# State-space layer on one Trainium2 core: two states in place of three stepped on GpSimd in the last two chunks

## The chip, the cores and the metric

The kernel runs on one core of one Trainium2 chip. The metric is the device time of one execution in microseconds (us); lower is better. TensorE is called PE below (PEld is its weight load), VectorE DVE, ScalarE ACT, GpSimd POOL and SyncE SP, as in the rows of the profile.

## The reference, cut to what matters

The program is a four-block vision tower on 32 images of 17 tokens (544 token columns, 256 features). The change lies in the mixer of the second block, a state-space layer with 512 inner channels and 16 states for each channel:

```
x_ssm, res = split(x @ W_in.T)                       # 512 channels each
x_conv = silu(depthwise_conv4(x_ssm) + conv_b)
delta  = softplus(x_conv);  A = -exp(A_log)          # A: 512 x 16
A_d = exp(delta[..., None] * A);  Bx = x_conv * x_conv
h_t = A_d[t] * h_{t-1} + Bx[t]                       # over the 17 tokens, each channel and state by itself
y_ssm[t] = x_conv[t] * sum over the 16 states of h_t
out = (y_ssm * silu(res) + D * x_conv) @ W_out.T
```

What follows it is a second block's feed-forward part (eight dense experts) and two more blocks; they are not touched.

## The kernel before, in words

The 512 channels are four chunks c = 0 to 3 of 128 partitions, and one state of one chunk is a plane of 128 partitions by 544 columns (32 images of 17 tokens). There are 64 planes. A plane is made in one of two ways, and `STEPPED = (3, 3)` (L37) says how many of the 16 states of a chunk go the second way: its first number is for the chunks 0 and 1, its second for the chunks 2 and 3. `SCANNED` (L38) is the rest, thirteen in every chunk, and `SCAN0` (L39) where each chunk's scanned planes begin in the one sequence of scans k = 0 to 51 (chunk 3 has k = 39 to 51).

Scanned planes. ACT writes the decay exp(A delta) of plane k into one of two pairs of PSUM banks (`decay`, L1263), DVE runs one `tensor_tensor_scan` over the 544 columns from PSUM and `bx` into one of eight ring slots (L1746), and PE adds the plane to its chunk's sum with four half-width multiplications by an identity (`plane_sum`, recorded under the helper's line L456, four records a plane). ACT must wait for scan k - 2 before it overwrites the banks, and DVE must wait for the sum of plane k - 8 before it overwrites a slot.

Stepped planes. ACT writes the decays straight to SBUF (`decay_stepped`, L1270), two of them after each of the scanned decays n = 2, 3, 4 of chunk 0 (for the pair of chunks 0 and 1) and of chunk 1 (for the pair of chunks 2 and 3). POOL then steps through the tokens for both chunks of a pair at once: one copy (L1069) and, for each of the 16 later tokens, a multiplication (L1071) and an addition (L1072), every one waiting for the one ahead of it. Each of these instructions covers 2 x 32 columns for each stepped state, so 128 x 192 with three.

The order of PE is written out by hand: the scanned sums of chunks 0 and 1, the stepped sums of both, then what follows here.

```
scanned_sums(2, range(SCANNED[2]))               # L674
scanned_sums(3, range(5))
stepped_sums(2, SCANNED[2])                      # waits for POOL (m_hp); then releases gate_y(2)
stepped_sums(3, 5)
scanned_sums(3, range(5, 9), STEPPED[1])
pe.wait_ge(sem("m_t1"), 3);  pe.wait_ge(sem("m_y"), 2)
project_out(0, range(4))
scanned_sums(3, range(9, 11), STEPPED[1])
project_out(1, range(4))
scanned_sums(3, range(11, SCANNED[3]), STEPPED[1])
pe.wait_ge(sem("m_y"), 3)
project_out(2, range(4))                         # L686, then the rest of the projection
```

The order of DVE is that of the scans, with the gating of a finished chunk (`gate_y`, L1733, L1735, L1736) put in after scan n = 3 of chunk 2 (for chunk 0), n = 6 of chunk 2 (for chunk 1), n = 8 of chunk 3 (for chunk 2) and after the last scan and the last sum (for chunk 3). `project_out` is recorded under L665. After the projection DVE adds to the residual (L1561) and the norm of the next part begins. The layer issues no DMA.

Of the kernel before, what the change touches and what calls it, by code (L numbers as in the profile page):

```python
# [33 lines left out]
ROT = 32  # L34
INNER = 4
STATE = 16
STEPPED = (3, 3)  # L37
SCANNED = [STATE - STEPPED[c // 2] for c in range(INNER)]  # L38
SCAN0 = [sum(SCANNED[:c]) for c in range(INNER + 1)]  # L39
RINGS = 8  # L40
# [75 lines left out]
def build(nc, dram, out, stop=99):  # L116
    CONST, const_np = constants()
    ctx = ExitStack()
    with ctx:
        sems = {}  # L120

        def sem(name):
            if name not in sems:
                sems[name] = ctx.enter_context(nc.semaphore(name))
            return sems[name]
# [53 lines left out]
        def carve(region, start, sizes):  # L179

            got = []
            for dims in sizes:
                n = int(np.prod(dims))
                v = region[:, start:start + n]
                if len(dims) == 2:
                    v = v.rearrange("p (a b) -> p a b", a=dims[0])
                if len(dims) == 3:
                    v = v.rearrange("p (a b c) -> p a b c", a=dims[0], b=dims[1])
                got.append(v)
                start += n  # L190
            return got, start
# [26 lines left out]

        PAIR = [2 * n * TOK for n in STEPPED]
        (cv, xc, delta, bx, sres, hs_ring, st0, st1), mend = carve(  # L220
# [233 lines left out]
        def _(pe):  # L454
# [151 lines left out]
            if stop >= 3:  # L606
# [27 lines left out]
                def plane_sum(c, plane, n):  # L634

                    for s in range(2):
                        last = mm(PS[:, 4 + 2 * (c % 2) + s, 0:HALF], ident if c < 2 else half_ident, half(plane, s),
                                  n == 0, n == STATE - 1)
                    return last

                def scanned_sums(c, planes, shift=0):

                    for n in planes:
                        k = SCAN0[c] + n
                        if n == 0 and c < 2:
                            pe.wait_ge(sem("m_res"), 1 + c)
                        if n == 0 and c >= 2:
                            pe.wait_ge(sem("m_t1"), c - 1)
                        pe.wait_ge(sem("m_hs"), k + 1)
                        plane_sum(c, hs_ring[:, k % RINGS, :], n + shift).then_inc(sem("m_sum"), 1)  # L650

                def stepped_sums(c, first):

                    g = c // 2
                    pe.wait_ge(sem("m_hp"), g + 1)
                    for n in range(STEPPED[g]):
                        last = plane_sum(c, stepped[g][:, 2 * n + c % 2, :], first + n)
                    if c < INNER - 1:
                        last.then_inc(sem("m_y_ps"), 1)

                def project_out(c, tiles):

                    for i in tiles:
                        o = PS[:N[i], 4 + i // 2, D * (i % 2):D * (i % 2) + D] if i < 4 else PS[:N[i], 0, 0:D]
                        last = nc.tensor.matmul(o, cv[:, c, T0[i]:T0[i] + N[i]], w_out[:, c, :], start=c == 0 and i % 2 == 0,  # L665
                                                stop=c == INNER - 1, skip_group_check=True)
                        if c == INNER - 1:
                            last.then_inc(sem("sum_ps"), 1)
# [8 lines left out]
                stepped_sums(3, 5)  # L677
                scanned_sums(3, range(5, 9), STEPPED[1])
                pe.wait_ge(sem("m_t1"), 3)
                pe.wait_ge(sem("m_y"), 2)  # L680
# [5 lines that stand above are left out]
# [1442 lines left out]
```

## Time and profile before

| what | us |
|---|---|
| median of 3 runs | 836.2 (835.3 to 836.37) |
| the profiled execution, its own time | 835.69 |
| span of the profiled execution | 833.9 |
| PE busy, share of the span | 763.6, 92% |
| DVE, ACT, POOL busy | 472.3, 374.0, 317.3 |
| mean granted PE clock | 0.947 of full speed |

The profiled execution has 1.79 us around its span. The layer lies between about 110 and 217 us of the span, and its scans between 132.5 and 206.6 us. A timeline row gives the start in the span, the length, the engine, the line and the number of instructions merged into it; in brackets stands how long the engine had been idle and what ended that. The length of a merged row runs from the first start to the last end.

### The profile page before, as it was taken

How to read it: one execution, taken by the hardware profiler on the slowest of the kernel's cores; microseconds unless marked ns; L12 is line 12 of the kernel's file. 1: busy time of each engine (PE TensorE's matmuls, PEld its weight loads, DVE VectorE, ACT ScalarE, POOL GpSimd, SP SyncE). 2: the span in 40 equal slices, each digit the busy share in tenths (PEclk: the TensorE clock that was granted, in tenths of full speed). 3: DMA queues.
4: the chain of work that ended last, by engine and by line, in shares of the span. 5: the costliest groups of instructions: out<-in, count | busy, mean ns of one | idle time of the engine just before them, and what ended most of it. 6: DMA issues, size and time to landing. Idle time of an engine off the chain costs nothing.

```text
span 833.9 us, 15870 instructions
## 1 busy us (share of the span) xinstructions
PE 763.6 (92%) x6403; PEld 672.6 (81%) x6403; DVE 472.3 (57%) x953; ACT 374.0 (45%) x844; POOL 317.3 (38%) x280
## 2 busy tenths in 40 slices
PE   6888896999999999999998899989999999999557
PEld 5675774577799999999995677789999999997345
DVE  0271678999572332333346866465655656554875
ACT  0231249644265666666512399545445444423120
POOL 0430012993264444444212743344354453302540
PEclk9896998999899999999998999999999999999659
DMA  9700040000005342221041000103223222000000
GB/s 339 259 1 1 1 202 1 0 1 0 1 1 209 125 178 92 101 96 58 1 182 45 1 2 3 58 1 130 77 84 121 101 76 77 2 1 1 4 4 28
DMA packets 13287, 55.53 MB, mean 67 GB/s; under 512 B 2752, under 2 KB 4498, under 8 KB 9246
## 3 DMA queue, kind: packets, MB, share of 16 engines
q1 hardware_dynamic: 13214, 54.51, 17.6%
q8 instruction: 51, 0.84, 0.4%
q14 instruction: 22, 0.18, 0.1%
HBM read 53.93 MB, written 0.58 MB: 65 GB/s over the span
## 4 chain that ended last, share of the span: by engine, by line
PE 73%; DVE 11%; POOL 7%; ACT 4%; issue 2%; DMA 2%; SPq 0%; DVEq 0%; POOLq 0%; ACTq 0%
PE PS L456 69%; POOL bc L1072 4%; POOL bc L1071 2%; PE PS L823 1%; DMA ring<-ws_dram 1%; PE PS L665 1%; PE PS L473 1%; DVE st L1461 1%; DVE xn L1482 1%; POOL rstd L1026 1%; DVE bc L1977 1%; ACT xT L1168 1%; DVE bc L1971 1%; DVE h L1561 1%; DVE bc L1967 1%
## 5 line engine op out<-in xcount | busy, mean ns | idle before, releaser
L456 PE MATMUL PS<-bc_r 128*128 128x272 f32 (+1 forms) x1608 | 313.8, 290 | 2.5 <-DVE w_in L1902 1.5
L456 PEld LDWEIGHTS PS<-bc_r 128*128 128x128 f32 (+1 forms) x1608 | 257.1, 189 | 4.2 <-issue 1.7
L456 PE MATMUL PS<-bc_r,ring_r 128*128 128x272 f32 x784 | 225.7, 290 | 0.0
L456 PE MATMUL PS<-bc 32*32 32x68 f32 (+11 forms) x1966 | 138.3, 309 | 29.9 <-DVE bc L1994 12.2
L456 PEld LDWEIGHTS PS<-bc_r,ring_r 128*128 128x128 f32 x784 | 148.9, 190 | 0.0
L456 PEld LDWEIGHTS PS<-bc 32*32 32x32 f32 (+8 forms) x1966 | 95.1, 148 | 65.3 <-issue 16.8
L1084 POOL TENSOR_TENSOR ring_r<-ring,bc_r 128x512 fp32r<-128x512 f32 x64 | 86.7, 1358 | 97.4 <-ACT bc_r L1295 94.6
L1112 POOL TENSOR_TENSOR ring_r<-ring,bc_r 128x768 fp32r<-128x768 f32 x44 | 82.1, 1867 | 102.2 <-ACT bc_r L1384 98.7
L1785 DVE TENSOR_TENSOR bc_r<-w_in,bc_r 128x544 fp32r<-128x544 f32 x64 | 47.4, 742 | 118.8 <-ACT bc_r L1317 118.5
L456 PE MATMUL PS<-ring_r,bc_r 128*128 128x272 f32 x512 | 100.5, 291 | 2.3 <-ACT bc_r L1317 1.5
L1902 DVE TENSOR_TENSOR w_in<-w_in,PS 128x272 f32<-128x272 f32 x88 | 38.5, 438 | 82.1 <-ACT w_in L1408 81.9
L1026 POOL TENSOR_TENSOR rstd<-var,cst 119x3 f32<-119x3 f32 (+3 forms) x16 | 14.2, 900 | 184.1 <-DVE var L1468 155.2
L456 PEld LDWEIGHTS PS<-ring_r,bc_r 128*128 128x128 f32 x512 | 81.9, 191 | 2.9 <-issue 2.8
L1316 ACT ACTIVATE w_in<-PS,w_b 128x544 f32<-128x544 f32 x64 | 45.8, 716 | 73.2 <-PE PS L456 73.2
L1408 ACT ACTIVATE w_in<-PS 128x272 f32<-128x272 f32 x88 | 34.9, 397 | 95.7 <-PE PS L456 94.0
L456 PE MATMUL PS<-ring_r 128*128 128x272 f32 x256 | 74.7, 292 | 0.0
L1909 DVE TENSOR_TENSOR bc_r<-w_in,bc_r 128x272 fp32r<-128x272 f32 x88 | 74.3, 844 | 0.1
L1746 DVE TENSOR_TENSOR_SCAN bc<-PS,bc 128x544 f32<-128x544 f32 x52 | 62.6, 1266 | 2.7 <-ACT PS L1263 2.7
L456 PE MATMUL PS<-bc,cst 128*128 128x272 f32 (+4 forms) x170 | 42.0, 412 | 10.8 <-DVE bc L1724 7.1
L456 PEld LDWEIGHTS PS<-ring_r 128*128 128x128 f32 x256 | 48.9, 191 | 0.0
L1263 ACT ACTIVATE PS<-bc,m_small 128x512 f32<-128x512 f32 x52 | 35.6, 689 | 28.6 <-DVE bc L1746 28.6
L1295 ACT ACTIVATE bc_r<-ring 128x512 fp32r<-128x512 f32 x64 | 39.9, 630 | 18.3 <-PE PS L665 13.2
(257 smaller groups left out, 1044.5 us busy)
## 6 DMA issues: line engine op xcount, KB each, us to landing
ring<-ws_dram SPq DMA_DIRECT2D x11, 1536.0 KB, 6.5
ring<-ws_dram SPq DMA_DIRECT2D x16, 1024.0 KB, 4.9
bc<-w_cat_dram SPq DMA_DIRECT2D x1, 3080.0 KB, 13.8
bc<-weight_row SPq DMA_DIRECT2D x8, 272.0 KB, 5.4
bc<-w_o_dram SPq DMA_DIRECT2D x2, 1024.0 KB, 12.5
ring<-w_all_dram SPq DMA_DIRECT2D x8, 256.0 KB, 4.9
bc<-patches_dram SPq DMA_DIRECT2D x6, 272.0 KB, 4.1
w_in<-w_in_dram SPq DMA_DIRECT2D x1, 1024.0 KB, 5.7
```

What stands on the lines that cost most here:

```text
L456: return nc.tensor.matmul(dst, lhsT, rhs, start=start, stop=stop)
L1072: ins = nc.gpsimd.tensor_tensor(now(t), now(t), b_t(t), ALU.add)
L1084: nc.gpsimd.tensor_tensor(lo1[:, q % RING1, :], raw1[:, q % RING1, :], as_f32(hi1[:, q % RING1, :]), ALU.subtract).then_inc(sem("w_lo"), 1)
L1112: nc.gpsimd.tensor_tensor(lo2[:, q % RING2, :], raw2[:, q % RING2, :], as_f32(hi2[:, q % RING2, :]), ALU.subtract).then_inc(sem("w_lo"), 1)
L1263: A(later(across(2 * (k % 2))), later(delta[:, c, :]), ACT.Exp, scale=al[:, c, n:n + 1])\
L1295: A(hi1[:, q % RING1, :], raw1[:, q % RING1, :], ACT.Copy).then_inc(sem("w_hi"), 1)
L1316: A(halves(act_f1[:, C % 3, :]), both(b), ACT.Relu, bias=w_b1[:, e, c:c + 1])
L1408: A(sil[:, u % 3, :], PS[:, 2 * (u % 2), 0:HALF], ACT.Silu).then_inc(sem("f2_s"), 1)
L1746: V.tensor_tensor_scan(hs_ring[:, k % RINGS, :], across(2 * (k % 2)), bx[:, c, :], 0.0, ALU.mult, ALU.add).then_inc(sem("m_hs"), 1)
L1785: V.tensor_tensor(h1[:, 2 * (C % SLOTS1) + LO, :], act_f1[:, C % 3, :], as_f32(h1[:, 2 * (C % SLOTS1) + HI, :]), ALU.subtract).then_inc(se ...
L1902: V.tensor_tensor(act_f2[:, u % 3, :], sil[:, u % 3, :], PS[:, 2 * (u % 2) + 1, 0:HALF], ALU.mult).then_inc(sem("f2_g"), 1)
L1909: V.tensor_tensor(half(h2[:, 2 * (C % SLOTS2) + LO, :], s), act_f2[:, u % 3, :], as_f32(half(h2[:, 2 * (C % SLOTS2) + HI, :], s)), ALU.sub ...
```

## The change

GpSimd steps two states in place of three in the chunks 2 and 3, and VectorE scans fourteen there in place of thirteen. The diff is one number; every loop bound, wait count and buffer size below follows from it.

```diff
-STEPPED = (3, 3)
+STEPPED = (3, 2)
 SCANNED = [STATE - STEPPED[c // 2] for c in range(INNER)]
 SCAN0 = [sum(SCANNED[:c]) for c in range(INNER + 1)]
```

So `SCANNED` becomes 13, 13, 14, 14, there are 54 scans, chunk 3 has k = 40 to 53, POOL's second stepping works on 128 x 128 with as many instructions as before, ACT writes four stepped decays in chunk 1 (after n = 2 and 3), PE's stepped sums of the chunks 2 and 3 have two planes each, and the last scanned stretch of chunk 3 has three planes, 11 to 13. The wait of POOL for its stepped decays (L1068) comes to 10 in place of 12.

## Rows read from the trace of the kernel before

**Rows 1.** The page, busy time of each engine over the span.

```profile
PE 763.6 (92%) x6403; PEld 672.6 (81%) x6403; DVE 472.3 (57%) x953; ACT 374.0 (45%) x844; POOL 317.3 (38%) x280
```

**Rows 2.** Chain that ended last, 193 to 218 us: start, length, what.

```profile
195.52 0.89 POOL bc L1072
...
213.00 3.90 PE PS L665 x18
```

**Rows 3.** Who waited for whom, 140 to 214 us: total, times, longest.

```profile
PE PS L456 <- POOL bc L1072: 0.5, 1, 0.5
```

**Rows 4.** Timeline of PE, 193 to 219 us.

```profile
196.45 9.43 PE L456 MATMUL PS<-bc,misc 128*128 128x272 f32 x40 [0.48 <-POOL bc L1072]
...
211.00 2.00 PE L456 MATMUL PS<-bc,misc 128*128 128x272 f32 x8
```

**Rows 5.** Timeline of PE's weight loads, 176 to 200 us (four are one plane).

```profile
182.97 0.77 PEld L456 LDWEIGHTS PS<-bc,misc 128*128 128x128 f32 x4 [2.32 <-DVE bc L1746]
...
191.24 0.76 PEld L456 LDWEIGHTS PS<-bc,misc 128*128 128x128 f32 x4 [0.31 <-DVE bc L1746]
...
194.78 0.76 PEld L456 LDWEIGHTS PS<-bc,misc 128*128 128x128 f32 x4 [0.42 <-DVE bc L1746]
```

**Rows 6.** Timeline of DVE, 172 to 214 us: scans and gatings of chunks 1 to 3.

```profile
174.06 1.01 DVE L1736 SCALAR_TENSOR_TENSOR bc<-bc,m_small 128x544 f32<-128x544 f32 x1
...
179.29 1.12 DVE L1735 TENSOR_TENSOR bc<-bc 128x544 f32<-128x544 f32 x1
180.44 1.28 DVE L1736 SCALAR_TENSOR_TENSOR bc<-bc,m_small 128x544 f32<-128x544 f32 x1
181.64 17.81 DVE L1746 TENSOR_TENSOR_SCAN bc<-PS,bc 128x544 f32<-128x544 f32 x15
199.50 0.72 DVE L1733 TENSOR_TENSOR bc<-PS,bc 128x544 f32<-128x544 f32 x1
200.26 0.72 DVE L1735 TENSOR_TENSOR bc<-bc 128x544 f32<-128x544 f32 x1
201.02 0.78 DVE L1736 SCALAR_TENSOR_TENSOR bc<-bc,m_small 128x544 f32<-128x544 f32 x1
201.72 4.83 DVE L1746 TENSOR_TENSOR_SCAN bc<-PS,bc 128x544 f32<-128x544 f32 x4
213.04 0.72 DVE L1733 TENSOR_TENSOR bc<-PS,bc 128x544 f32<-128x544 f32 x1 [6.49 <-PE PS L456]
```

**Rows 7.** Timeline of ACT, 150 to 162 us: decays of chunk 1.

```profile
155.83 0.67 ACT L1263 ACTIVATE PS<-bc,m_small 128x512 f32<-128x512 f32 x1
156.44 1.32 ACT L1270 ACTIVATE bc<-bc,m_small 128x512 f32<-128x512 f32 x2
```

**Rows 8.** Timeline of DVE, 150 to 176 us: scans of chunk 1.

```profile
156.53 1.29 DVE L1746 TENSOR_TENSOR_SCAN bc<-PS,bc 128x544 f32<-128x544 f32 x1 [0.55 <-ACT PS L1263]
158.37 14.28 DVE L1746 TENSOR_TENSOR_SCAN bc<-PS,bc 128x544 f32<-128x544 f32 x12 [0.55 <-ACT PS L1263]
```

**Rows 9.** Timeline of POOL, 167 to 200 us: start and end of its second stepping.

```profile
167.94 0.52 POOL L1069 COPY bc<-bc 128x192 f32<-128x192 f32 x1
...
193.86 0.89 POOL L1072 TENSOR_TENSOR bc<-bc 128x192 f32<-128x192 f32 x1
...
195.52 0.88 POOL L1072 TENSOR_TENSOR bc<-bc 128x192 f32<-128x192 f32 x1
```

**Rows 10.** Groups of POOL by form: count, busy us, mean ns, idle before.

```profile
L1084 POOL TENSOR_TENSOR ring_r<-ring,bc_r 128x512 fp32r<-128x512 f32 x64 | 86.7, 1358 | 97.4 <-ACT bc_r L1295 94.6 <-DVE ring_r L1548 1.8 <-DVE xn L1482 1.0
L1112 POOL TENSOR_TENSOR ring_r<-ring,bc_r 128x768 fp32r<-128x768 f32 x44 | 82.1, 1867 | 102.2 <-ACT bc_r L1384 98.7 <-DVE bc_r L1548 2.5 <-DVE xn L1482 1.0
```

**Rows 11.** Windows: length, busy PE, PEld, DVE, ACT, POOL, then PEclk, DMA.

```profile
183.00:187.00 4.00, 4.00 (x10) 2.85 (x11) 4.00 (x4) 2.52 (x4) 3.61 (x6) 0.58 0.00 0
...
196.45:213.00 16.55, 16.55 (x73) 13.82 (x74) 9.98 (x10) 3.71 (x6) 0.00 (x0) 1.00 0.00 1
...
224.50:231.30 6.80, 6.78 (x34) 6.78 (x35) 4.97 (x16) 0.01 (x1) 5.02 (x5) 0.51 0.00 0
```

## The prediction

> **What bounds the kernel now.** PE is busy for 92% of the span [rows 1], but that is a mean over stages, so I read the chain of waits inside this layer next. It runs along POOL's stepping, whose last addition starts at 195.52 us, and from there along PE alone, through the remaining sums and the projection that begins its last stretch at 213.00 us [rows 2]. A chain names who came last, not by how much. The table of waits gives that: PE waited for POOL once, for 0.5 us [rows 3]. So although POOL stands in the chain through both its steppings, only half a microsecond of it is visible on PE; had POOL been done long before, PE would have met its next bound at once. Which one that is, the timelines tell. From 196.45 us PE works without a gap: ten planes in 9.43 us, 0.943 us each, and later the last two from 211.00 us [rows 4]. Just before that it had been starting a plane every 1.18 us, at the beat of the scans: 191.24 to 194.78 us for three planes [rows 5]. DVE itself runs through: fifteen scans in 17.81 us, which with a scan of 1.29 us is one every 1.18, then the gating of chunk 2, then four more scans; it stands still only afterwards, 6.49 us, until PE has added the last plane [rows 6]. So three engines run close together here: POOL is the bound by a hair, DVE's scans are just behind, and from there on PE has a queue of work.
>
> **The change part by part.** Call k the number of the scan. The fifteen scans from 181.64 us are k = 33 to 47, and PE's plane of 194.78 us is k = 43, the last that its written order has ahead of the stepped planes.
>
> ACT loses two stepped decays. In chunk 1 each pair (1.32 us) stands between two scanned decays (the one of 155.83 us is followed by the pair at 156.44), and the scans next to it start 1.84 us apart in place of 1.18 (156.53, 158.37) [rows 7, 8]. ACT is the bound there, so each pair costs the scans 0.66 us. The change takes the third pair away, the one at 156.44 us: the decay of n = 5 then follows at once, as the scan that used its banks before (n = 3) is over when the one of 156.53 us starts, and every later scan comes **0.66 us earlier**. Bounds: nothing, if the scans are held up again before k = 44, and 0.66. DVE has no other idle time in that stretch, so I take 0.66. The first stepped sums are not in the way: the last scan of chunk 1 is the eighth of the twelve from 158.37 us and ends at 158.37 + 7 x 1.18 + 1.29 = 167.92, now 167.26, and PE is through with it at about 168.2; POOL's first stepping, which is not changed, is over by 167.94, where the copy of the second starts [rows 9].
>
> POOL's second stepping keeps its 33 instructions, each with 64 of 192 columns fewer. A step takes 1.66 us (193.86 to 195.52) [rows 9]. No row has this operation with 128 columns. Above, an instruction costs what it costs now, and POOL ends at 196.4 (195.52 + 0.88 = 196.40) as before. Below, it shrinks in proportion, 0.55 us for each of 16 steps, 8.9 us in all. Nearest are the two-input groups with 512 and 768 columns, 1358 and 1867 ns, so 1.99 ns a column [rows 10]: 0.13 us for each of two instructions, 16 x 0.25 = 4.1 us, and POOL ends at about 192.3. It will be seen that this price hardly matters.
>
> DVE gets two scans more, at k = 39 and at the end, 2 x 1.18 us. Chunk 3 begins one k later, so PE's order now has k = 44 ahead of the stepped planes. In the old order that scan was ready for PE at 194.78 + 1.18 = 195.96 us; less 0.66 that is 195.30.
>
> PE keeps all 64 planes; they only change places. In the old order 14 planes and three rounds of projection stood between 196.45 us and the last sum. In the new one it is k = 44, two and two stepped planes, then 4 + 2 + 3 scanned ones: 14 again, with the same projections between, and they start at 195.30 us. PE reaches the stepped planes at 195.30 + 0.94 = 196.24, with POOL done at 192.3; if POOL did not shorten at all, it would wait until 196.45, and 0.21 us of the gain would go. That is the whole of POOL's price.
>
> What is late next? The gating of chunk 2 comes one scan later on DVE, 199.50 + 1.18 - 0.66 = 200.02 us, with its sums ready at 195.30 + 3 x 0.94 = 198.1 and PE asking for it only after nine planes, at 203.8. The last scan ends at 206.55 + 2.36 - 0.66 = 208.25 us; PE comes to that plane at about 211.0 + 0.94 - 1.15 = 210.8. So the two scans added are covered by PE's own queue, with 2.5 us to spare; without that cover they would cost up to 1.7 us. The eight ring slots do not stop DVE: k = 53 needs the sum of k = 45, which PE has done by about 201.6.
>
> **Sum:** 195.30 against 196.45 is **1.15 us**, 0.49 of it from PE's wait for POOL and 0.66 from the ACT pair; the tail behind it keeps its length. Against the profiled execution's own 835.69 us (span 833.9 and 1.79 around it) this is 834.5; that execution lies 0.5 us below the median of the runs, 836.2, and against the median it is 835.05. I write 835.0.
>
> One cost I cannot place exactly. Where DVE's gating runs beside POOL, it is drawn out: L1735 and L1736 took 1.12 and 1.28 us for chunk 1, and L1736 took 1.01 for chunk 0, against 0.72 and 0.78 for chunk 2 after POOL's end [rows 6]. That is 0.40 + 0.50 + 0.23 = 1.13 us in front of k = 33, and which instructions meet depends on the phase of POOL's steps. After the change both gatings still run beside POOL, which ends at 192, so I take the same 1.13. Ends: none of it (1.13 more gain), or both gatings like chunk 1's, 2 x 0.90 (0.67 less). The scans themselves do not suffer: they come every 1.18 us beside POOL and (4.83 - 1.29) / 3 = 1.18 without it.
>
> The Trainium skill says in "SBUF — State Buffer", section "Who interferes with whom", that a VectorE instruction with two SBUF inputs contends with a GpSimd instruction that reads SBUF, and that the one that comes second waits for the whole of the other. Rows 6 agree on who suffers: the scan has one input in PSUM. By that rule a shorter POOL instruction also blocks for less: with 1.41 in place of 1.66 us a step, 1.13 would become about 0.96, and the sum 1.3 instead of 1.15.
>
> **Rivals.** Changes of over 0.2% (1.67 us) are about what a measurement of this kernel can tell from no change.
>
> First, the gatings of the chunks 0 and 1 fall clear of POOL's reads in the new phase. All of 1.13 us would make the gain 2.28 us, 833.9; from 0.52 us on it is over 1.67. For it: POOL's steps are shorter, and chunk 0's L1735 went unhindered before. Against: POOL is still at work without a pause at both. 0.25. The rule of the skill's SBUF page named above would bring a part of this, not all of it.
>
> Second, POOL's instructions do not shorten with fewer columns, so the change does not do what it says on that side; POOL ends at 196.4 and the gain is 0.94 us, 835.3. Against it is the slope of rows 10. 0.05.
>
> Third, on the other side: PE's granted clock falls inside its queue of 14 planes. It does so in this very layer: PE had stood idle for 2.3 us before 182.97 [rows 5], and from 183 to 187 us the mean granted clock was 0.58 of full speed, part of it the lower level of 1.2 GHz [rows 11]. At 191.24 PE was again waiting for scans, so this one was made good. A like fall after 195 us would lie on the path: 6.8 us at 0.51, as at 224.5, costs 6.8 x 0.49 = 3.3 us, and the kernel would be 2.2 us slower, 838.4. It decides from 2.82 us of loss, 5.8 us at that level. Against it: 1.00 through 196.45 to 213 although PE had waited 0.4 us before each plane ahead of it; the change takes its largest pause there away. 0.06, and 0.03 for the same after the layer, where the low stretch at 224.5 may lengthen; it may also shorten, by at most 3.3 us (0.03).
>
> **How the numbers follow.** The forecast, a gain between 0.5 (contention at its worst) and 1.67 us, has 0.58. Within 0.2%: that and the second rival, 0.63. Faster: 0.25 + 0.03 = 0.28. Slower: 0.06 + 0.03 = 0.09. The range goes from 836.2 - 2.28 - 0.5 = 833.4 (contention gone, half a microsecond from the clock after the layer) to 835.05 + 0.67 + 0.5 = 836.2, and to 836.4 with the part of the slower cases that is needed.
>
> **What would show it.** Right: stepped decays of chunk 1 in two pairs, and the scans 0.66 us earlier behind them; POOL's last L1072 at about 192; no wait of PE for POOL; PE's unbroken queue starting at 195.3; the last scan ending at 208.3 with DVE then waiting some 3 us for PE; gate_y of chunk 3 at about 211.9. Wrong: a wait of PE for a scan after 196 us, a PE clock below 1.00 there, gatings of another length, or a time after the layer that does not carry the gain on.

## The result and the profile after

The changed kernel took 833.74 us (median of 20 runs, 830.34 to 835.27) against 835.85 us for the kernel before (20 runs, 833.78 to 838.26). The ratio is 0.9972 with a 95% interval of 0.9962 to 0.9981: faster by 0.28%, about 2.3 us, with 1.6 to 3.2 in the interval. One execution of the changed kernel in its third series, 1082.48 us at a mean granted clock of 0.643, is in none of the ratios. The prediction had 835.0 us and a gain of 1.15, with its largest chance on a change within 0.2%; what came about is the gain of its first rival, in part.

Two single executions differ by more than the change does, also in stages that it does not touch. So the layer is compared by its own length ("the length" below), from the start of the first scan to the start of `gate_y` of chunk 3 (the last L1733), which needs the last sum. In the kernel before that is 213.04 [rows 6] less this row's 132.49:

```profile
132.49 2.46 DVE L1746 TENSOR_TENSOR_SCAN bc<-PS,bc 128x544 f32<-128x544 f32 x2
```

that is 80.55 us. DVE's timeline of the changed kernel gives 211.59 - 132.78 = 78.81 us, so 1.74 us less:

```profile
132.78 2.46 DVE L1746 TENSOR_TENSOR_SCAN bc<-PS,bc 128x544 f32<-128x544 f32 x2
...
154.98 1.29 DVE L1746 TENSOR_TENSOR_SCAN bc<-PS,bc 128x544 f32<-128x544 f32 x1 [0.29 <-ACT PS L1263]
156.82 15.46 DVE L1746 TENSOR_TENSOR_SCAN bc<-PS,bc 128x544 f32<-128x544 f32 x13 [0.55 <-ACT PS L1263]
172.20 0.69 DVE L1733 TENSOR_TENSOR bc<-PS,bc 128x544 f32<-128x544 f32 x1
172.93 0.72 DVE L1735 TENSOR_TENSOR bc<-bc 128x544 f32<-128x544 f32 x1
173.69 1.05 DVE L1736 SCALAR_TENSOR_TENSOR bc<-bc,m_small 128x544 f32<-128x544 f32 x1
...
178.95 0.72 DVE L1735 TENSOR_TENSOR bc<-bc 128x544 f32<-128x544 f32 x1
179.71 1.05 DVE L1736 SCALAR_TENSOR_TENSOR bc<-bc,m_small 128x544 f32<-128x544 f32 x1
180.68 18.99 DVE L1746 TENSOR_TENSOR_SCAN bc<-PS,bc 128x544 f32<-128x544 f32 x16
...
201.79 6.00 DVE L1746 TENSOR_TENSOR_SCAN bc<-PS,bc 128x544 f32<-128x544 f32 x5
211.59 0.72 DVE L1733 TENSOR_TENSOR bc<-PS,bc 128x544 f32<-128x544 f32 x1 [3.80 <-PE PS L456]
```

Three things are to be seen. From 156.82 us the scans of chunk 1 run through, where before there was one more gap of 0.55 us [rows 8]. The gatings of the chunks 0 and 1 have L1735 at 0.72 us both times and L1736 at 1.05, where chunk 1's had 1.12 and 1.28 [rows 6]. And the two scans more end at 207.79 us, with DVE then still waiting 3.80 us for PE. The weight loads of PE, from a timeline that ends at 200 us (so that its last row is cut there), and its multiplications:

```profile
182.01 0.76 PEld L456 LDWEIGHTS PS<-bc,misc 128*128 128x128 f32 x4 [1.73 <-DVE bc L1746]
...
193.82 0.76 PEld L456 LDWEIGHTS PS<-bc,misc 128*128 128x128 f32 x4 [0.43 <-DVE bc L1746]
195.00 5.11 PEld L456 LDWEIGHTS PS<-bc,misc 128*128 128x128 f32 x23 [0.42 <-DVE bc L1746]
```

```profile
182.01 21.51 PE L456 MATMUL PS<-bc,misc 128*128 128x272 f32 x80 [1.30 <-DVE bc L1746]
203.36 1.89 PE L665 MATMUL PS<-w_out,bc 128*119 128x256 f32 x8
...
208.64 2.91 PE L456 MATMUL PS<-bc,misc 128*128 128x272 f32 x12
```

PE's queue of 14 planes starts at 195.00 us, 62.22 us after the first scan (before 196.45 - 132.49 = 63.96), and the row of PE waiting for POOL [rows 3] is gone. In the table of who waited for whom, 140 to 214 us, PE and its weight loads wait for scans and no longer for POOL:

```profile
PEld PS L456 <- DVE bc L1746: 15.7, 31, 1.7
...
PE PS L456 <- DVE bc L1746: 2.6, 4, 1.3
```

POOL's timeline has its last addition at 190.10 us:

```profile
190.10 0.65 POOL L1072 TENSOR_TENSOR bc<-bc 128x128 f32<-128x128 f32 x1
```

It ends 4.2 us ahead of PE's queue. The 1.74 us are thus 0.49 us of waiting for POOL, 0.66 us of the ACT pair (`gate_y` of chunk 0 starts 39.42 us after the first scan, before 40.08) and 1.13 - 0.54 = 0.59 us of the gatings (k = 33 starts 47.90 us after the first scan, before 49.15, which is 0.66 + 0.59).

The time measured over all runs, 1.6 to 3.2 us less, holds this 1.74. The rest of the two spans is not the same, though. Ahead of the first scan, where the change does nothing, the changed kernel took 0.29 us more. From `gate_y` of chunk 3 to the end it was 833.9 - 213.04 = 620.86 us before and is 831.3 - 211.59 = 619.71 us, 1.15 less ("the tail" below). The largest part of it, 1.23 us, lies in one place, some 210 us behind the layer. DVE's L1519 and the second L1464 behind it are the same two instructions in both kernels, 5.15 us apart before and 3.92 after, and the windows show PE at a lower clock between them before (columns as in [rows 11]). Before:

```profile
428.90 0.72 DVE L1519 TENSOR_TENSOR xT<-xT,xn 128x544 f32<-128x544 f32 x1
...
434.05 0.17 DVE L1464 BATCH_NORM_AGGREGATE mv<-st 119x2 f32<-119x6 f32 x1
...
429.40:432.90 3.50, 3.50 (x17) 3.20 (x16) 1.66 (x5) 0.00 (x0) 0.00 (x0) 0.51 0.95 397
```

Changed:

```profile
427.26 0.72 DVE L1519 TENSOR_TENSOR xT<-xT,xn 128x544 f32<-128x544 f32 x1
...
431.18 0.17 DVE L1464 BATCH_NORM_AGGREGATE mv<-st 119x2 f32<-119x6 f32 x1
...
427.70:431.20 3.50, 3.50 (x31) 3.25 (x30) 2.73 (x10) 0.00 (x0) 0.00 (x0) 1.00 1.01 418
```

### The profile page after: what moved, and what is told of

Its sections match the earlier page's. It is cut to its first block, busy times and chain, and to the rows that moved or that the text cites. A ratio compares the mean times of both kernels' runs of the same rounds, so it can differ in the third digit from the quotient of the medians.

```text
span 831.3 us, 15876 instructions
## 1 busy us (share of the span) xinstructions
PE 760.7 (92%) x6403; PEld 668.1 (80%) x6403; DVE 478.1 (58%) x955; ACT 374.2 (45%) x844; POOL 311.0 (37%) x280
## 4 chain that ended last, share of the span: by engine, by line
PE 76%; DVE 13%; ACT 5%; issue 2%; DMA 2%; POOL 1%; SPq 1%; DVEq 0%; ACTq 0%; POOLq 0%
PE PS L456 73%; DVE bc L1746 1%; PE PS L823 1%; DMA ring<-ws_dram 1%; PE PS L665 1%; PE PS L473 1%; DVE st L1461 1%; ACT bc L1270 1%; DVE xn L1482 1%; POOL rstd L1026 1%; DVE h L1561 1%; DVE bc L1977 1%; DVE bc L1971 1%; ACT xT L1168 1%; DVE bc L1967 1%
## 5 line engine op out<-in xcount | busy, mean ns | idle before, releaser
L1902 DVE TENSOR_TENSOR w_in<-w_in,PS 128x272 f32<-128x272 f32 x88 | 38.5, 438 | 79.7 <-ACT w_in L1408 79.2
L1746 DVE TENSOR_TENSOR_SCAN bc<-PS,bc 128x544 f32<-128x544 f32 x54 | 64.8, 1265 | 2.2 <-ACT PS L1263 2.2
```

What stands on the lines that cost most here:

```text
L1746: V.tensor_tensor_scan(hs_ring[:, k % RINGS, :], across(2 * (k % 2)), bx[:, c, :], 0.0, ALU.mult, ALU.add).then_inc(sem("m_hs"), 1)
L1902: V.tensor_tensor(act_f2[:, u % 3, :], sil[:, u % 3, :], PS[:, 2 * (u % 2) + 1, 0:HALF], ALU.mult).then_inc(sem("f2_g"), 1)
```

## The experiments

The lengths of the layer and the times against the kernel before, all from profiled executions and timed runs on the chip:

| kernel | length, us | L1735 and L1736 of chunks 0, 1 beyond 0.72 and 0.78 | tail, us | ratio (95%) |
|---|---|---|---|---|
| before | 80.55 | 1.13 | 620.86 | 1 |
| changed | 78.81 | 0.54 | 619.71 | 0.9972 (0.9962 to 0.9981) |
| changed, second time | 78.83 | 0.55 | 620.00 | 0.9976 (0.9962 to 0.9990) |
| changed, third time | 78.82 | 0.55 | 619.35 | 0.9974 (0.9959 to 0.9989) |
| ACT pair put back | 79.13 | 0.19 | 621.10 | 0.9988 (0.9975 to 1.0002) |
| before, pair taken apart | 80.37 | 1.64 | 621.41 | 1.0006 (0.9990 to 1.0023) |
| before, POOL on two states | 78.92 | 0.26 | 621.57 | 0.9977 (0.9963 to 0.9992) |
| POOL behind a short memset | 78.95 | 0.68 | 619.34 | 0.9970 (0.9956 to 0.9984) |
| POOL paused at the gatings | 78.30 | 0.03 | 619.75 | 0.9977 (0.9966 to 0.9988) |
| single decays | 77.83 | 0.50 | 620.97 | 0.9958 (0.9942 to 0.9975) |
| single decays, early sums | 77.11 | 0.50 | 620.89 | 0.9951 (0.9932 to 0.9970) |
| all three edits | 77.20 | 0.30 | 621.21 | 0.9944 (0.9924 to 0.9965) |

The length repeats to 0.02 us for one kernel, the time does not; so the verdicts below rest on the length, and the ratios say whether the time contradicts it.

**The changed kernel again, twice.** No edit.

> The changed kernel once more, beside the others on the same chip. Theory: length of the layer 78.8 us, its gatings of chunks 0 and 1 0.27 us longer each than unhindered ones; a time 1.5 to 2.5 us below the kernel before. Rival (part of the gain comes from the clock or the weight loads after the layer): the time between the layer's end and the end of the kernel differs from before by more than 0.5 us again, in the same direction.

> The changed kernel a third time, beside the run with all three edits. Theory: length of the layer 78.8 us, 2 us longer than that run's; its time 1.5 to 2.5 us below the kernel before. Rival: the layer's length does not decide, and the two times are the same.

Lengths 78.83 and 78.82 us, ratios 0.9976 and 0.9974. The theory on the length holds. But the sign of the rival came too: the tails, 832.1 - 212.10 = 620.00 us and 831.6 - 212.25 = 619.35 us, are 0.86 and 1.51 us shorter than before's, in the same direction as the first time. In both, as in the first, L1519 and L1464 are 3.92 us apart at a clock of 1.00. So the gain behind the layer repeats in the profiled executions of this kernel. It does not follow the length: the kernels with single decays have shorter layers and tails of 620.89 to 621.21 us. What sets the clock there was not tested. Against the run with all three edits (77.20 us, 0.9944) the length is 1.62 us longer and not 2; the intervals of the two times overlap, so the time leaves the third run's rival open.

**The ACT pair put back.**

```diff
                         if c < 2 and 2 <= n < 2 + STEPPED[c]:
                             decay_stepped(c, 2 * (n - 2))
                             decay_stepped(c, 2 * (n - 2) + 1)
+                        if c == 1 and n == 4:
+                            for z in range(2):
+                                A(later(spare[:, z, :]), later(delta[:, 2 + z, :]), ACT.Exp, scale=al[:, 2 + z, 0:1])
```

> The changed kernel with the third pair of ACT's stepped decays put back in chunk 1 as a dummy (two exps into unused SBUF after n = 4). Measure: the layer's length from the first scan to gate_y of chunk 3, 80.55 us before and 78.81 us changed. Theory (gain = 0.49 us POOL wait + 0.66 us ACT pair + 0.60 us shorter gatings): the scans fall back by 0.66 us, PE's queue starts 0.66 us later, length 79.47 us (up to 0.6 us either way from the gatings), POOL still not waited for. Rival (POOL's shorter stepping alone made the gain): length stays 78.8.

Measured: 212.90 - 133.77 = 79.13 us, inside the band given and under its middle. The gap is back, and the gatings came out shorter. DVE's timeline of this kernel (its line 1750 is the scan, 1739 and 1740 the gating):

```profile
157.81 1.29 DVE L1750 TENSOR_TENSOR_SCAN bc<-PS,bc 128x544 f32<-128x544 f32 x1 [0.55 <-ACT PS L1264]
159.65 14.28 DVE L1750 TENSOR_TENSOR_SCAN bc<-PS,bc 128x544 f32<-128x544 f32 x12 [0.55 <-ACT PS L1264]
...
180.42 0.72 DVE L1739 TENSOR_TENSOR bc<-bc 128x544 f32<-128x544 f32 x1
181.19 0.87 DVE L1740 SCALAR_TENSOR_TENSOR bc<-bc,m_small 128x544 f32<-128x544 f32 x1
```

With the pair's 0.66 us and the gatings' 0.54 - 0.19 = 0.35 us the sum is 78.81 + 0.66 - 0.35 = 79.12. The pair is a term of the gain: POOL is as early here as in the changed kernel, and the layer is longer by what the scans lost.

**Before, with the third pair taken apart.**

```diff
-                        if c < 2 and 2 <= n < 2 + STEPPED[c]:
+                        if c < 2 and 2 <= n < 4 + (c == 0):
                             decay_stepped(c, 2 * (n - 2))
                             decay_stepped(c, 2 * (n - 2) + 1)
+                        if c == 1 and n in (7, 10):
+                            decay_stepped(1, 4 + n // 10)
```

> The kernel before, with three stepped states everywhere, but the third pair of stepped decays of chunk 1 taken apart into single ones after n = 7 and n = 10. Theory: the scans come about 0.5 to 0.66 us earlier, but PE still waits for POOL, whose end does not move, so the wait grows to 1.0 to 1.2 us and the length stays 80.5 us. Rival (scans bound PE, POOL's wait counted for little): length about 79.9.

Measured: 212.79 - 132.42 = 80.37 us, so nearly nothing, as the theory has it; but the wait did not grow. PE's timeline:

```profile
196.20 9.43 PE L456 MATMUL PS<-bc,misc 128*128 128x272 f32 x40 [0.45 <-POOL bc L1072]
```

The reason is in the third column of the table: the scans gained 0.66 us and lost 1.64 - 1.13 = 0.51 us of it in the gatings, which now met POOL's instructions at a worse moment. POOL's end moved by 0.19 us (63.72 in place of 63.91 us after the first scan), and the length by 0.18. It is POOL's end that sets this length; that the scans alone would not help is shown less clearly than meant, since they hardly moved.

**Before, with POOL on two of three states.** The third stepped state of the chunks 2 and 3 is not stepped; its decays are summed as they are, so the output is not the reference's.

```diff
                 for g in range(2):
+                    S = (3, 2)[g]
...
-                    now = lambda t: (st0, st1)[g].rearrange("p (n q t) -> p n q t", n=STEPPED[g], t=SEQ)[:, :, :, t]
+                    now = lambda t: (st0, st1)[g].rearrange("p (n q t) -> p n q t", n=STEPPED[g], t=SEQ)[:, 0:S, :, t]
```

> The kernel before with thirteen scans a chunk and all decays, but POOL's second stepping covers two of its three states (the third one's recurrence in chunks 2 and 3 is left out; its decays are summed as they are). Theory: PE finds the stepped planes ready after the plane of k = 43 and gains its 0.49 to 0.73 us of waiting, length 79.8 us, or 79.2 if the gatings also become 0.6 us shorter in the new phase of POOL. Rival (POOL's shorter stepping alone made the gain): 78.8 us.

Measured: 214.33 - 135.41 = 78.92 us, which lies nearer to the rival's 78.8 than to the theory's 79.2. The gatings decide between them. They fell to 0.26 us beyond the unhindered, so by 0.87 and not by the 0.6 that I had put in, and 80.55 - 0.73 - 0.87 = 78.95. So POOL's shorter stepping, without a scan or a decay being moved, is worth 1.63 us: 0.73 by ending earlier, 0.87 by how it meets DVE. From this kernel to the changed one the terms are: the ACT pair gone, 0.66 us less; gatings of 0.54 in place of 0.26, 0.28 more; and one more scan ahead of PE's queue with one plane less in it, 1.18 - 0.94 = 0.24 more; 78.92 - 0.66 + 0.28 + 0.24 = 78.78, measured 78.81. (The 0.73 here are the 0.49 of the sum and these 0.24.) The rival is right in its number to some 0.1 us, but not in that the other terms are nothing: they nearly cancel. Its instructions in two forms, from its groups in the changed kernel:

```profile
L1072 POOL TENSOR_TENSOR bc<-bc 128x192 f32<-128x192 f32 x16 | 14.2, 887 | 1.3
...
L1072 POOL TENSOR_TENSOR bc<-bc 128x128 f32<-128x128 f32 x16 | 11.3, 707 | 1.3
...
L1071 POOL TENSOR_TENSOR bc<-bc 128x192 f32<-128x192 f32 x16 | 9.8, 616 | 1.3
L1071 POOL TENSOR_TENSOR bc<-bc 128x128 f32<-128x128 f32 x16 | 8.3, 516 | 1.3
```

**POOL's phase shifted by a memset.**

```diff
+                    if g == 1:
+                        link(nc.gpsimd.memset(spare[:, 0, 0:96], 0.0))
                     link(nc.gpsimd.tensor_copy(now(0), b_t(0)))
```

> The changed kernel with one POOL memset of 96 columns (about 0.26 us with its wait) ahead of the second stepping, which shifts the phase of POOL against DVE's gatings and nothing else; POOL has about 5 us to spare. Theory (the gatings' collisions with POOL set when the scans come): L1735 and L1736 of chunks 0 and 1 become 0.3 to 0.9 us longer in all, and the length grows by as much, 79.1 to 79.7 us. Rival (collisions do not reach the end): length 78.8 us whatever the gatings do.

Measured: 211.86 - 132.91 = 78.95 us. POOL's second stepping starts 35.61 us after the first scan in place of 35.48, so the shift is half of the 0.26 us meant. The gatings are 0.14 us longer (L1735 of chunk 0 took 0.85 us), and the length grew by just that. The expected 0.3 to 0.9 us did not come; the link from gatings to length held. By itself 0.14 us would be little to go by; the next run has more.

**POOL paused at the gatings.**

```diff
                     for t in range(1, SEQ):
+                        if g == 1 and t in (4, 7):
+                            pool.wait_ge(sem("m_y"), 1 + t // 7)
                         link(nc.gpsimd.tensor_tensor(now(t), now(t), now(t - 1), ALU.mult))
```

> The changed kernel, POOL standing still during DVE's two gatings (it waits for m_y at two of its steps) and so ending its stepping about 2.7 us later, at some 193.4 us. Theory: L1735 and L1736 take 0.72 and 0.78 us, the scans come 0.54 us earlier, length 78.3 us although POOL ends later. Rival (POOL's end still bounds PE): length 78.8 or more.

Measured: 213.35 - 135.05 = 78.30 us, 0.51 less than the changed kernel, with POOL's last addition at 194.67 us, 2.3 us later after the first scan. POOL's timeline shows the two pauses (in this kernel L1073 is the multiplication), and DVE's what they free:

```profile
176.90 0.47 POOL L1073 TENSOR_TENSOR bc<-bc 128x128 f32<-128x128 f32 x1 [2.22 <-DVE bc L1738]
...
182.66 0.46 POOL L1073 TENSOR_TENSOR bc<-bc 128x128 f32<-128x128 f32 x1 [2.01 <-DVE bc L1738]
```

```profile
175.21 0.73 DVE L1737 TENSOR_TENSOR bc<-bc 128x544 f32<-128x544 f32 x1
175.97 0.79 DVE L1738 SCALAR_TENSOR_TENSOR bc<-bc,m_small 128x544 f32<-128x544 f32 x1
...
180.97 0.72 DVE L1737 TENSOR_TENSOR bc<-bc 128x544 f32<-128x544 f32 x1
181.72 0.79 DVE L1738 SCALAR_TENSOR_TENSOR bc<-bc,m_small 128x544 f32<-128x544 f32 x1
```

A POOL that works later makes the layer shorter. That shows both parts of the theory: POOL's end no longer bounds, and its reads beside the gatings cost the path what they add to L1735 and L1736. In the time the half microsecond is not seen (0.9977 against 0.9972 to 0.9976, with intervals of 0.2 to 0.3%).

**Single decays.**

```diff
-                        if c < 2 and 2 <= n < 2 + STEPPED[c]:
+                        if c == 0 and 2 <= n < 2 + STEPPED[c]:
                             decay_stepped(c, 2 * (n - 2))
                             decay_stepped(c, 2 * (n - 2) + 1)
+                        if c == 1 and n in (2, 4, 6, 8):
+                            decay_stepped(c, n // 2 - 1)
```

> The changed kernel with its two pairs of stepped decays in chunk 1 taken apart into single ones after n = 2, 4, 6 and 8. Theory: the 0.40 and 0.66 us that the pairs still cost the scans go too, length 77.8 us (gatings may shift it by 0.5). Rival (the scans are no longer the bound ahead of PE's queue): 78.8 us.

Measured: 211.23 - 133.40 = 77.83 us, as expected. DVE's timeline has 25 scans without a gap where the changed kernel had two:

```profile
142.21 29.64 DVE L1748 TENSOR_TENSOR_SCAN bc<-PS,bc 128x544 f32<-128x544 f32 x25 [0.55 <-ACT PS L1263]
```

**Single decays and early stepped sums.** With the decays of the run before:

```diff
-                scanned_sums(3, range(5))
+                scanned_sums(3, range(1))
                 stepped_sums(2, SCANNED[2])
-                stepped_sums(3, 5)
-                scanned_sums(3, range(5, 9), STEPPED[1])
+                stepped_sums(3, 1)
+                scanned_sums(3, range(1, 9), STEPPED[1])
```

> The changed kernel with single stepped decays in chunk 1 as in the run before, and PE's stepped sums of chunks 2 and 3 put right after the first scanned plane of chunk 3 in place of the fifth. Theory: PE then uses the 0.24 us that it waits for every scan, four planes of it 0.95 us, on top of 1.06 us from the decays: length 76.8 us, time some 2 us below the changed kernel. Rival: PE now waits for POOL at the stepped planes (which end at about 190.8 us), and the length stays at 77.8 us or more.

Measured: 210.81 - 133.70 = 77.11 us, 0.72 less than the run before and not 0.95. PE's weight loads, up to 200 us, say where the rest stayed:

```profile
190.27 0.76 PEld L456 LDWEIGHTS PS<-bc,misc 128*128 128x128 f32 x4 [0.49 <-issue]
191.46 8.55 PEld L456 LDWEIGHTS PS<-bc,misc 128*128 128x128 f32 x38 [0.44 <-POOL bc L1072]
```

PE came to the stepped planes at 190.27 + 0.94 = 191.21 us and found them at 191.46; the rival had a quarter of a microsecond of it. The kernel is 0.49% faster than the one before (0.9951).

**All three edits.** The single decays, the pauses, and the stepped sums after three planes of chunk 3.

> The changed kernel with single stepped decays in chunk 1, POOL paused during the two gatings, and the stepped sums of chunks 2 and 3 after the third scanned plane of chunk 3 (POOL now ends about 59.2 us after the first scan, PE reaches that point at 59.3 us). Theory: the terms add: 77.83 us of the run with single decays, less 0.50 us of gatings, less two planes of 0.24 us, length 76.9 us. Rival (with the scans earlier, PE waits for POOL's paused stepping): length 77.3 us or more.

Measured: 212.29 - 135.09 = 77.20 us, between theory and rival. Nearly all of the 0.3 us is chunk 0's L1735: now earlier, it met POOL ahead of the pause and took 1.02 us. POOL's last addition started at 194.07 us and ended at 194.73; PE, through with the plane before at 193.78 + 0.94 = 194.72, started at 194.78, so it lost some 0.06 us. PE's weight loads, up to 200 us:

```profile
194.78 5.34 PEld L456 LDWEIGHTS PS<-bc,misc 128*128 128x128 f32 x24 [0.24 <-POOL bc L1074]
```

With the gatings as measured the terms add: 77.83 - 0.20 - 0.48 = 77.15. POOL is now as late as PE. The kernel's ratio, 0.9944, is the lowest of all, but cannot be told from the 0.9951 of the run before; both beat the changed kernel by their medians (832.1 and 832.65 us against 833.7 to 834.06 for it in the repeats), with intervals that overlap.

## Why the prediction was off, point by point

**The bound.** POOL by a hair, the scans just behind, then PE's own queue: right. PE's wait for POOL, 0.49 us, went, and the next bound showed at once: PE waits for every scan until 195.00 us.

**The ACT pair.** 0.66 us predicted, 0.66 measured on `gate_y` of chunk 0, and lost again when the pair was put back.

**POOL's price.** Predicted 1.41 us a step and an end at 192.3; measured 1.27 a step (188.83 to 190.10 for the last two additions) and 190.75, as the addition fell from 0.89 to 0.65 us where the slope of [rows 10] gave 0.76. It did not matter, as the prediction said: POOL was already clear of PE's queue.

**The contention at the gatings: the step that failed.** The prediction took the same 1.13 us after the change as before; it was 0.54. That is the missing 0.59 us: 1.15 + 0.59 = 1.74, which passes the 1.67 that the text had set as the limit between no change and faster. The ends were right (0 to 1.80), and the first rival had named this place and its limit of 0.52 us, with a chance of 0.25; the forecast's value in between was the guess that a POOL still at work would hinder as much. So the sum carried a measured term over unchanged where both its parts moved, and the range held the result because its ends were wide.

The rows show how the term is made. Before, POOL around the gatings of the chunks 0 and 1:

```profile
173.51 0.99 POOL L1071 TENSOR_TENSOR bc<-bc 128x192 f32<-128x192 f32 x1
...
179.21 0.62 POOL L1071 TENSOR_TENSOR bc<-bc 128x192 f32<-128x192 f32 x1
179.91 1.23 POOL L1072 TENSOR_TENSOR bc<-bc 128x192 f32<-128x192 f32 x1
```

Changed:

```profile
173.16 1.00 POOL L1072 TENSOR_TENSOR bc<-bc 128x128 f32<-128x128 f32 x1
...
178.99 1.19 POOL L1072 TENSOR_TENSOR bc<-bc 128x128 f32<-128x128 f32 x1
```

L1735 starts while a POOL instruction is running and takes longer by what is left of that instruction, less about 0.15 us: before, at 179.29, 0.54 us of the multiplication was left, and L1735 took 0.40 longer; in the run with the memset 0.27 was left, and it took 0.13 longer. Where at most 0.15 was left, or POOL's next instruction started after L1735, it took 0.72 or 0.73. The POOL instruction that starts beside L1735 is held up in its turn (0.99 to 1.23 us in the rows above), and L1736 then meets it. L1736 took longer by the undisturbed length of that instruction less 0.38 us, in every kernel of the table where POOL was at work then: 0.50 and 0.23 us beside a long addition or multiplication (0.89, 0.61 us), 0.27 and 0.09 beside a short one (0.65, 0.47 us). So of the 0.59 us, 0.40 is luck of phase, as L1735 of chunk 1 no longer starts just after a POOL instruction. The other 0.19 is L1736, with 0.27 twice in place of 0.23 and 0.50, and there the shorter instructions tell: with POOL at work without a pause, 0.54 is the most that the two can lose.

The estimate from the Trainium skill's "SBUF — State Buffer", section "Who interferes with whom", pointed the right way but fell short: it made 1.13 into about 0.96. The trace agrees with the section in that the scans keep their 1.18 us beside POOL and the gatings do not.

**The scans added.** They were to be covered by PE's queue with 2.5 us to spare; the last scan ended at 207.79 us, PE came to its plane at about 208.64 + 2 x 0.94 = 210.5, and DVE waited 3.80 us in all. Right. (Between PE's wait and the last sum stand two rounds of projection, not three as the text says; as they are the same before and after, the sum does not change.)

**The clock.** It was to stay at its full level in PE's queue: it did, and the dip ahead of the queue [rows 11] went too. Behind the layer the clock did change. The low stretch at 224.5 us became shorter, as the third rival had allowed with a chance of 0.03: 0.76 on the mean of 224.5 to 231.5 us in place of 0.51. That gave next to nothing: DVE's L1775 at 239.51 us comes 27.92 us after `gate_y` of chunk 3, and before, at 241.10, it came 28.06 us after it. What counted was the stretch at 429 us, which the prediction did not look at. Windows of the changed kernel, columns as in [rows 11]:

```profile
183.00:187.00 4.00, 4.00 (x14) 2.30 (x14) 4.00 (x5) 2.31 (x4) 3.45 (x7) 1.00 0.00 0
195.00:211.50 16.50, 16.50 (x74) 13.77 (x74) 12.72 (x12) 5.54 (x8) 0.00 (x0) 1.00 0.00 1
224.50:231.50 7.00, 6.95 (x44) 6.65 (x44) 6.72 (x15) 3.10 (x6) 6.20 (x6) 0.76 0.00 0
```

**The time.** 833.74 us lies in the range of 833.4 to 836.4, 1.3 us under the value given. Of that 0.59 is the gatings, and 0.35 the median of before itself, which moved from 836.2 (3 runs) to 835.85 (20 runs). The rest can be chance or the tail, which the prediction left at its length but for small chances. In the three profiled executions of the changed kernel the tail was 0.9 to 1.5 us shorter, which with the layer's 1.74 would be 2.6 to 3.3 us; the ratios give 2.0 to 2.3, with intervals that hold 1.74 as well. The run with POOL paused has 2.25 us of the layer and 1.1 of the tail in its trace, and its time is 1.0 to 2.8 us lower, less than the two together. On the other side, the mean clock was 0.950 to 0.954 in the 20 runs of the changed kernel and 0.944 to 0.951 in 35 of the one before, though a part of that is the dip inside the layer, which cost nothing. So the layer's 1.74 us and their parts are shown; how much of the measured time comes from the clock behind the layer stays open.

## What to carry to other kernels

When an engine holds a long piece of the chain of waits, ask how long the next engine really waited for it: here 0.49 us at the end of two long steppings, although the second one ended more than 5 us earlier after the change. Most of the gain came through the runner-up, so cost every engine that the moved work touches: ACT's decays set the scans back, and POOL's reads drew out DVE's gatings. Where two engines hinder each other by where their instructions happen to meet, a term measured before is one draw from a range, and a change of any length ahead of it draws again. The range can be narrowed by setting the two engines' rows side by side: the part that follows the length of the other's instruction can be forecast, the part that follows the phase needs both ends. When one execution differs from the next by more than the change is worth, measure the stage between two rows of its own, and what lies ahead of it and behind it apart: taken together, the two hid here that the tail had become shorter.

## What the runs showed of the hardware

With a third fewer columns (192 to 128), POOL's multiplication fell from 0.61 to 0.47 us and its addition, whose second input is one row repeated for each state, from 0.89 to 0.65: 0.14 and 0.24 us for the same 64 columns, where the slope of the wide groups gave 0.13 for either. Why the addition lost more was not tried.

The longest pause of PE's weight loads near the gatings went from 2.32 us [rows 5] to 1.73 (before 182.01 us), and the granted clock, which had fallen to 0.58 on the mean of 183 to 187 us, stayed at 1.00. It fell there again, to 0.59, in the kernel before with its pair taken apart, where the pause was 2.83 us, and in no other run of the table (pauses of 0.91 to 1.86 us). The dip had cost nothing before, as PE was waiting for scans again by 191.24 us. A stretch of 3.5 us at 0.51, some 210 us behind the layer, went along with 1.23 us more between the same two instructions of DVE.
